# Recommendation tower: the transposed embeddings stored feature by feature

### Which function is being tuned?

```python
e = jnp.stack([tbl_0[ids[:, 0]], ..., tbl_26[ids[:, 26]]], axis=1)     # 512 x 27 x 128
dot = jnp.einsum('bnd,bmd->bnm', e, e)
iu, ju = jnp.triu_indices(27, k=1)
z = dot[:, iu, ju]                                                       # 512 x 351
h = jnp.concatenate([z, dense_ctx], axis=1)
h = jnp.maximum(h @ W_top1 + b_top1, 0.0)                                # 367 -> 512
h = jnp.maximum(h @ W_top2 + b_top2, 0.0)                                # 512 -> 256
y = h @ W_top3                                                           # 256 -> 1
```

### What does the change do?

`emb_t` had, for each tile, sample and quadrant, 32 neighbouring places of which 27 are used and five hold zeros. It now has, for each tile and feature, 128 neighbouring samples, and no unused places. ScalarE's copies read and write runs of neighbouring columns. A product matmul takes a sample's 27 features with a step of 128 elements (512 bytes), for its weights and for its moving data alike; its weights are 27 columns instead of 32. VectorE clears the whole of `pairs` at the start, instead of the unused places of `emb_t` and one slot of `pairs`, and copies out of the products take 27 partitions instead of 32 where they took 32.

```diff
-        emb_t = sb("emb_t", [D, TILES, SETS, NQ, QUAD])
+        emb_t = sb("emb_t", [D, TILES, F, P])
...
-                        col, height = (lead0, lead) if leading else (all0, QUAD)
+                        col, height = (lead0, lead) if leading else (all0, F)
...
-                    for q in range(0, NQ, TILE_SAMPLES):
-                        some = emb_t[:, t, k * CHUNK + s, q:q + TILE_SAMPLES, :]
-                        out = gram_out(t, k)[QUAD * q:QUAD * (q + TILE_SAMPLES), s, 0:TILE_SAMPLES * F]
-                        last = nc.tensor.matmul(out, some.rearrange("d q f -> d (q f)"), some[:, :, 0:F],
+                    for q in range(NQ):
+                        sample = emb_t[:, t, :, QUAD * q + k * CHUNK + s]
+                        last = nc.tensor.matmul(gram_out(t, k)[QUAD * q:QUAD * q + F, s, 0:F], sample, sample,
                                                 start=True, stop=True)
...
-            nc.vector.memset(emb_t[:, :, :, :, F:QUAD].rearrange("d t s q f -> d (t s q) f"), 0.0)
-            nc.vector.memset(pairs[:, :, SLOTS - 1, :], 0.0).then_inc(padded, 1)
+            nc.vector.memset(pairs[:], 0.0).then_inc(padded, 1)
...
-                nc.scalar.copy(emb_t[:, t0:, :, :, h].rearrange("d t s q -> d t q s"),
-                               small_ps[h % 2][:, t0 * P:B].rearrange("d (t q s) -> d t q s", t=TILES - t0, q=NQ)
+                nc.scalar.copy(emb_t[:, t0:, h, :],
+                               small_ps[h % 2][:, t0 * P:B].rearrange("d (t x) -> d t x", t=TILES - t0)
                                ).then_inc(small_moved, 1)
...
-                    emb_t[:, t, :, :, places[0]:places[-1] + 1].rearrange("d s q f -> d f q s"),
-                    rows_t_ps[n % 2][:, 0:len(places) * P].rearrange("d (f q s) -> d f q s", f=len(places), q=NQ)
+                    emb_t[:, t, places[0]:places[-1] + 1, :].rearrange("d f x -> d (f x)"),
+                    rows_t_ps[n % 2][:, 0:len(places) * P]
                 ).then_inc(rows_moved, 1)
```

### Where does the old version spend its time?

One profiled execution on the slowest core, in us unless ns is written; L12 is line 12 of the kernel. 1 busy time (PEld: TensorE's weight loads), 2 busy tenths in 40 slices (PEclk: granted clock), 3 DMA queues, 4 the chain that ended last, 5 costly groups with the idle time before them and its releaser, 6 DMA issues.

```text
span 141.9 us, 3650 instructions
## 1 busy us (share of the span) xinstructions
PE 99.6 (70%) x1504; PEld 84.5 (60%) x1504; DVE 66.6 (47%) x201; ACT 80.1 (56%) x213; POOL 78.3 (55%) x81
## 2 busy tenths in 40 slices
PE   5805967296939392887941999846897659939894
PEld 5804734284728181656831989745796639828792
DVE  6284065645564372809199400694009910198100
ACT  3002050638292655647499990699919992888321
POOL 2777787778778787878787777777720000000000
PEclk9995599869986999779996599999999999986999
DMA  1445444444444444344497222221210000000000
GB/s 42 111 157 165 164 151 150 161 157 153 151 166 158 150 155 149 129 154 146 94 362 244 58 55 60 61 53 45 55 42 7 0 0 5 7 2 5 5 0 1
DMA packets 6711, 13.93 MB, mean 98 GB/s; under 512 B 2043, under 2 KB 2619, under 8 KB 6694
## 3 DMA queue, kind: packets, MB, share of 16 engines
q1 hardware_dynamic: 4326, 8.84, 16.9%
q0 software_dynamic: 2368, 4.85, 13.0%
HBM read 13.69 MB, written 0.00 MB: 97 GB/s over the span
## 4 chain that ended last, share of the span: by engine, by line
PE 31%; DMA 26%; ACT 23%; SPq 10%; issue 6%; DVE 4%; DVEq 0%; ACTq 0%
DMA table<-tbl_dram 26%; ACT pairs L237 13%; PE h_ps L325 10%; PE h_ps L371 9%; PE gram_ps L356 4%; PE rows_t_ps L338 3%; SPq L262 3%; DVE pairs L237 3%; ACT emb_t L508 3%; SPq L260 2%; SPq L272 2%; SPq L267 2%; PE rows_t_ps L371 2%; ACT h L522 2%; ACT table_hi L482 2%
## 5 line engine op out<-in xcount | busy, mean ns | idle before, releaser
L301 POOL DMA_INDIRECT rows<-tbl_dram,ids_sb x74 | 77.6, 1048 | 24.5 <-issue 22.3
L325 PE MATMUL h_ps<-onehot,table_hi 125*128 125x512 f32 (+1 forms) x72 | 33.1, 479 | 20.6 <-ACT onehot L494 14.4
L237 DVE COPY pairs<-gram_ps 32x80 f32<-32x80 f32 (+2 forms) x120 | 26.9, 224 | 30.9 <-PE gram_ps L356 29.2
L237 ACT COPY pairs<-gram_ps 32x80 f32<-32x80 f32 (+5 forms) x136 | 28.8, 212 | 10.2 <-PE gram_ps L356 8.4
L325 PEld LDWEIGHTS h_ps<-onehot,table_hi 125*128 125x128 f32 x72 | 16.9, 237 | 26.7 <-ACT onehot L494 17.0
L482 ACT CAST table_hi<-table 125x1024 fp32r<-125x1024 f32 x9 | 9.4, 1046 | 38.0 <-DMA table<-tbl_dram 31.8
L325 PE MATMUL h_ps<-onehot,table_lo 125*128 125x512 f32 (+1 forms) x72 | 30.3, 439 | 0.7 <-DVE table_lo L434 0.7
L447 DVE TENSOR_SCALAR onehot<-small_ids_sb,small_row 125x512 fp32r<-125x512 int32 (+1 forms) x66 | 26.1, 466 | 2.9 <-DMA small_ids_sb<-small_ids_dram 2.8
L434 DVE TENSOR_TENSOR table_lo<-table,table_hi 125x1024 fp32r<-125x1024 f32 x9 | 11.0, 1225 | 30.7 <-ACT table_hi L482 30.7
L508 ACT COPY emb_t<-rows_t_ps 128x512 f32<-128x512 f32 (+1 forms) x20 | 18.7, 996 | 3.0 <-PE rows_t_ps L338 2.9
L325 PEld LDWEIGHTS h_ps<-onehot,table_lo 125*128 125x128 f32 x72 | 16.6, 230 | 3.5 <-DVE table_lo L434 1.0
(11 more groups left out here) (28 smaller groups left out, 34.5 us busy)
## 6 DMA issues: line engine op xcount, KB each, us to landing
table<-tbl_dram SPq DMA_DIRECT2D x9, 500.0 KB
small_ids_sb<-small_ids_dram SPq DMA_DIRECT2D x9, 250.0 KB
w_sb<-w1p_dram SPq DMA_DIRECT2D x1, 1280.0 KB, 6.5
rows<-tbl_dram,ids_sb POOLq DMA_INDIRECT x74, 3.8
w_sb<-w_dram SPq DMA_DIRECT2D x1, 512.0 KB, 8.9
pairs<-dense_t_dram SPq DMA_DIRECT2D x4, 8.0 KB, 2.7
ids_sb<-ids_dram SPq DMA_DIRECT2D x1, 54.0 KB, 2.8
vectors_sb<-vectors_dram SPq DMA_DIRECT2D x1, 4.0 KB, 16.4
```

The costliest lines, as they stand in the source:

```text
L237: last = engine_copy(dst, src.rearrange("p s j -> p j s"))
L301: nc.gpsimd.indirect_dma_start(rows[:, ROW_NO[t, p], :], None, tables[f], IndirectOffsetOnAxis(ap=ids_sb[:, t, f:f + 1], axis=0),).then_in ...
L325: last = nc.tensor.matmul(out, part[:, h % 2, c, :], onehot[:, n % RING, 0:B - first_tile(h) * P], start=(c == 0 and part is table_hi), st ...
```

### How long did it take before?

| What | Before |
|---|---|
| median of 3 runs | 145.21 us |
| profiled execution | 143.66 us, span 141.9 us |
| PE (matmul) busy | 99.6 us, 70% of the span |
| ACT (ScalarE) busy | 80.1 us, 56% |
| POOL (GpSimd) busy | 78.3 us, 55% |
| DVE (VectorE) busy | 66.6 us, 47% |
| copies into `emb_t` from transposed rows, L508 | 20, mean 996 ns, 18.7 us |
| copies into `emb_t` from picked rows, L500 | 9, mean 1027 ns, 9.2 us |
| product matmuls, L356 | 1024 records, 12.3 us busy |
| chain that ended last | PE 31%, DMA 26%, ACT 23% |

### What was predicted before the run?

From 70 us on, the tile pipeline of ScalarE and TensorE was taken to bound the kernel. TensorE's plus 4 us against ScalarE's minus 2.1, perhaps 3, was netted as plus 1.5 to 2: 147.0 us, range 140.8 to 156.0.

### Did it help?

New time over old: 1.029, so slower.

| What | Before | After |
|---|---|---|
| median of 4 runs | 145.16 us | 150.33 us |
| ratio of the times | 1 | 1.029 (95% interval 1.022 to 1.036) |
| profiled execution | 143.66 us, span 141.9 us | 151.27 us, span 149.5 us |

Some executions of a kernel take up to 2% longer than its others, so the ratios and intervals here compare the shorter ones and are not quotients of the medians.

What follows compares the result with a forecast made beforehand.

Steps and rivals of the forecast that it cites:

- ScalarE's copies get shorter and save 2 to 3 us: ScalarE's copies into the transposed embeddings on the chain: 0.43 us saved per full copy, minus 2.1 us, perhaps minus 3.
- A step doubles the time: TensorE's product stages: if reads pay ScalarE's factor of two, four stages on the chain grow by about 6 us.
- both operands losing more than a factor of two: TensorE's product matmuls: if weights and moving data both lose that much, the kernel goes over 150 us.
- The pause of 2.46 us in the last tile: Last tile's pause: it may swallow some of the product stages' growth of about 6 us, leaving plus 4.
- The way to the other side: TensorE's product matmuls: four overlapping quadrants hide the step, only savings stay, 142.0 us; faster by over 1%: 0.36.

### Why was the prediction right on the outcome, and where its sum was off?

**The main cause.** TensorE reads a sample's 27 features from places 512 bytes apart, for weights and moving data alike, and a stage of 64 product matmuls takes 3.35 us. With the same kernel reading neighbouring elements it takes 1.27 us, and the kernel 142.5 us, 1.5% below the kernel before on the same chip (interval 0.2% to 2.9%) instead of 2.9% above. Put alone into the kernel before, the step makes it 7.9% slower. The new writes and the 27 weight columns are not to blame.

The prediction was 147.0 us, slower as the likeliest outcome, with 140.8 to 156.0 us as its range; the time was 150.33 us. Its terms, 4 us more for TensorE and 2.1 to 3 us less for ScalarE, give a net of 1.0 to 1.9 us, where it wrote 1.5 to 2; by the ratio of 1.029 the kernel lost 4.2 us. In the profiled executions the span grew by 7.6 us, from 141.9 to 149.5. By parts of the chain:

| Part | Before | After | Difference |
|---|---|---|---|
| start to the first layer of tile 0 | 84.13 | 84.46 | +0.33 |
| from there to the copies of tile 1's first products | 5.67 | 6.98 | +1.31 |
| to tile 2's first product stage | 15.14 | 14.52 | -0.62 |
| that stage, to the first copies | 1.32 | 3.39 | +2.07 |
| to the last tile's products | 16.09 | 15.66 | -0.43 |
| from there to the last tile's first layer | 9.38 | 11.95 | +2.57 |
| the rest | 10.17 | 12.54 | +2.37 |

- **ScalarE's copies get shorter and save 2 to 3 us.** Right. A full copy fell from 1061 to 586 ns, a little more than the 0.43 us that were estimated (a column from 1.69 to 0.79 ns, the factor of two that was then assumed for TensorE), and with the step taken out again the last tile's first layer begins at 128.76 us instead of 131.73: 3.0 us earlier. That is a rough size, as the clock differed: from 78 to 80 us it was 0.50 in both, but in the kernel before it stayed there until 82 us, and the 16 matmuls of the last small table took 4.55 us there against 3.70, while from 92 to 100 us it was 0.75 to 0.82 without the step and 1.00 before. The timed ratio, 0.985, is 2.2 us.
- **A step doubles the time, so four stages on the chain grow by 6 us, less what the pause swallows, 4 us left.** The mechanism was right, the size off. One operand with the step costs 0.95 us a stage, both together 2.1 us, so a stage takes 2.6 times as long and not twice. By the Trainium skill, SBUF — State Buffer, Specifications (TRN2), on 16-byte cachelines, accesses that each fall on a new line are penalised, while two hits on each line keep the full rate; the runs agree on both sides, with 3.35 us a stage at 512 bytes and 1.28 us at 8. On the chain the growth is smaller than four times 2.1 us. Three stages are left on it, since the last tile's second one now runs while VectorE copies the first one's products, and one of the three had taken 1.8 us before. The three terms with a product stage in the table, less 0.86 us that belongs to the hold-up told below, make 5.1 us. That this is near the 6 us is luck: the factor was too small and the number of stages too large. The prediction also said that with both operands losing more than a factor of two the time goes over 150 us; it did, but some 3 us of it are the hold-up, which the prediction didn't have.
- **The pause of 2.46 us in the last tile swallows some 2 us.** In the kernel before TensorE stood still from 124.16 to 126.62 us, in the middle of the last tile's second product stage, and the growth was to disappear in that. This step failed. The pause vanished, but it had cost only 0.30 us: VectorE was busy with the first half's copies until 127.56 us and went on at 127.86. What the first half's products lost, from 1.39 us to 3.49 until VectorE could start, came through whole.
- **Nothing else slows down.** This was assumed in silence, and it failed. With both operands stepped, instructions of the other engines that read SBUF are held up while a stage runs: the cast of a table 3.13 us instead of 1.05, seven one-hots 5.11 instead of 2.40, four activations 4.61 instead of 1.14. With the weights alone stepped the one-hots took 2.41 us, with the moving data alone stepped the activations 1.16. This eats what the shorter copies had saved by the first layer: 84.46 us against 82.86 with the step taken out. It adds 0.86 us in the last tile, where ScalarE comes late. About 0.5 us more lies between (activations of 1.35 and 1.42 us instead of 1.14). By this estimate, from the profiled executions, the hold-up makes 3 us, against about 5 us from the stages' length. A kernel with stages made as long by more matmuls, one operand stepped and the other engines undisturbed, was 6.0% slower; its stages were longer still, by pauses, so it can't price the rest; it shows that a loss comes about without the hold-up.
- **The clock.** No term in the sum. TensorE waited 3.60 us ahead of the last tile's first layer, in place of 0.86 us, and then had a granted clock of 0.50 (the level of 1.2 GHz) from 137 to 140 us. That stretch makes 2.4 us of the 7.6 us between the profiled executions. It isn't the step's alone: with neighbouring elements the clock was 0.50 there too and the rest took 13.0 us. So it may be why the profiled spans differ by more than the 4.2 us of the timed ratio, and nothing is built on it. The clock also hides in the table's first row, the other way round: from 78 to 82 us it was 0.50 in the kernel before and 1.00 after, so that without it the +0.33 us would have been larger.
- **The way to the other side**, TensorE hiding the step at 142.0 us, didn't come about; 142.0 was near what the kernel takes where there is no step to hide, 142.5 us.

### What carries over to other kernels?

Where a transposed tile is written by one engine in one order and read by TensorE in another, one of the two reads or writes with a step, and at 512 bytes either paid for it here; count elements, and give the run to the side that reads most often on the chain. Here ScalarE saves 0.475 us a copy on 24 full copies, 11.4 us, of which 2 to 3 us reach the end, while TensorE pays 2.1 us a stage, with three of eight stages on the chain, and holds up the others besides. A fp32 step of 8 bytes cost nothing, so a layout that keeps two features of a sample close may serve both; that wasn't tried with real data. After a layout change, look also at groups that the diff doesn't touch: a longer mean there is a sign that they share something.

### What did the runs show of the hardware that was not expected?

- TensorE's reads of SBUF with a 512-byte step for both operands hold up instructions of ScalarE and VectorE that read SBUF, three to six times their length at the worst (cast 1044 to 3126 ns, one one-hot 412 to 2560 ns, an activation 368 to 2236 ns). The size varies: four such activations beside a stage took 4.61 us in the changed kernel and 1.67 us with the step put alone into the kernel before. Copies from PSUM into SBUF kept 0.21 to 0.23 us. By the Trainium skill, SBUF — State Buffer, in Who interferes with whom, only the port pair shared by VectorE and GpSimd makes engines wait, and ScalarE and TensorE wait for nobody; here the measurement differs, and it decides. With the weights alone stepped the one-hots showed nothing of it (2.41 us for seven), with the moving data alone the activations didn't (1.16 us for four).
- The costs of the stepped weights and of the stepped moving data nearly add up: a stage takes 1.27 us with neither, 2.25 and 2.21 us with one, and 3.35 us with both. The same section of the Trainium skill gives TensorE two independent read ports. The sum of the two costs doesn't show that independence, whatever lies between the ports and the memory.
- ScalarE's write pays for the step as well: 586 ns in one run, 1061 ns with 512 bytes between its elements, for 512 columns.
- What exactly in SBUF is shared was not separated from the rest, and whether it is the reading of SBUF that makes an instruction suffer rests on which ones did, not on a run made for it.
